# Raw edges and source numbers loaded ahead of the gathers, and extra rows split into two fp32r parts

## Chip, cores and metric

The kernel runs on one core of a Trainium2 chip. The metric is the device time of one execution in microseconds (us); three executions of the kernel before took 1023.86, 1024.82 and 1029.19 us, with a median of 1024.82. The engines are TensorE (PE; its weight loads are PEld), VectorE (DVE), ScalarE (ACT), GpSimd (POOL) and SyncE (SP), each with its own instruction stream; they meet at semaphores.

## What is computed

A graph convolution over 6250 nodes with 256 features and 206250 directed edges (100000 pairs in both directions, and a loop at each node, in an order sorted by target), followed by a mixture of two of eight feed-forward experts. Cut to what matters here:

```python
def _L0_gnn_ref(x, edge_index, k_centers, W, b, prelu_a):
    loop = arange(N)
    src, dst = concatenate([edge_index[0], loop]), concatenate([edge_index[1], loop])
    deg = segment_sum(ones_like(dst), dst, num_segments=N)
    dinv = rsqrt(deg)
    norm = dinv[src] * dinv[dst]
    h = x @ W
    out = segment_sum(h[src] * norm[:, None], dst, num_segments=N) + b
    return where(out > 0, out, prelu_a * out)

x = x + _L0_gnn_ref(_layernorm(x), edge_index, 7, W, b, prelu_a)
x = x + _L0_ffn_ref(_layernorm(x)[None], ...)[0]    # top 2 of 8 experts, gelu, layer norm
```

What this study is about is the segment sum: for each target node, the sum of the rows of `h` (scaled by `dinv`) of all its source nodes.

## The kernel before

The nodes lie in T = 49 blocks of 128. A prologue of some 90 us makes the table `tab`: 49 tiles of scaled rows of `h`, each row held as a high and a low fp32r part (2 x 256 columns), so that fp32r matmuls with both parts add up to nearly full precision. Two kinds of blocks follow.

**Dense blocks** (41, the list DENSE): the block's edges become a 6272-column matrix of counts `adj`, how often each source is a neighbour of each target, and 49 matmuls with `tab` (L2005) give the block's sums. The counts are made from the block's raw edges. POOL loads the raw edges of two blocks at once by an indirect DMA (`load_edges`, L755) into one of two slots of `raw`, DVE takes source and target apart (`decode`), TensorE turns the result (`turn_edges`), ScalarE keeps it (`keep_edges`). Then in four steps s = 0 to 3, DVE makes one-hots (`hot_step(b, s)`: hot_src and hot_key at L1012), TensorE multiplies them into counts (`count_edges(b, s)`, L1981) and ScalarE casts these into `adj` (`keep_counts(b, k, s)`, L1720, two casts for a step). hot_src and hot_key have two buffers, so DVE can be one step ahead.

**Gathered blocks** (8, the list GATHERED: 10, 15, ... 45): they have no counts. POOL fetches their rows from `h_rows`, a copy of the table in DRAM, in SUMMED = 35 indirect DMAs (`fetch_round`, L815), one for each of the first 35 edges of 128 nodes. Every five rounds make a group; groups after the first are added to the first by an accumulating DMA (`add_group`, L828), and DVE adds up the rest (`add_partials`, L1270). Edges beyond the 35th of a node are the "extra rows": POOL fetches 2 x 128 of them (`load_extra_rows`, L785) and TensorE adds them to their nodes by a one-hot matmul in fp32 (`sum_extra`, L2018). The sources of both come from lists that POOL loads first: `load_node_src` (L766), of which DVE makes row numbers in `node_rows`, and `load_extra_src` (L774).

TensorE's order is written out by hand in `window(i)`, one window for each dense block: for each step s it counts step s of the block after (b = i + 1), then multiplies a quarter of `adj` of this block with `tab`. Where the block is the one after a gathered block, `sum_extra` follows the third quarter. DVE's order is `rows_of(b)`: hot_step(b, 0), then the gathered block's `add_extra` if the block b - 2 follows a gathered block, `decode` if b is odd, hot_step(b, 1), and so on with the norms and sums (`x1_sum`, `x1_stats`, `x1_norm`) of the block multiplied before; `add_partials` stands at its end. ScalarE's order is `counts(b)`. POOL goes through the windows too: at window i it issues at most a raw load (for i odd), a node_src load, and eight rounds of fetches (PACE); a raw load waits for its slot, thus for DVE's decode. Ahead of the windows, POOL loads three raw slots, two node_src and all extra_src, and adds the low parts of the table to `h_rows` (`add_low_rows`, L798) once SP has stored the high parts of that piece (L631). SP then stores each finished block `x1` (L634) and reloads `x` for the block after the next (L636), in the order of blocks.

Of the kernel before, what the change touches and what calls it, by code (L numbers as in the profile page):

```python
# [6 lines left out]
ALU = mybir.AluOpType  # L7
# [44 lines left out]
GFIRST, GCYCLE = 10, 5  # L52
FETCH_FROM, PACE = 2, 8
# [17 lines left out]
def gnn_ffn_kernel(nc, a, out, E):  # L71
# [36 lines left out]
    GATHERED = list(range(GFIRST, T - 3, GCYCLE))  # L108
# [26 lines left out]
    N_STARTS = N_KEYS + len(LISTED)  # L135
    TABLE_PARTS = ((0, 8), (HELD, 32), (8, 16), (32, 40), (16, HELD), (40, T))
    LAST = (ND - 1) % 2
    assert DENSE[ND - 3:] == [T - 3, T - 2, T - 1] and ROWS <= HALF
    assert len(LISTED) == 1 and BOTH == P and SUMMED < P and T * P > N

    def rounds(i):

        at = (i - FETCH_FROM) * PACE
        return [divmod(j, SUMMED) for j in range(max(0, at), min(at + PACE, NGATH * SUMMED))]

    def rows_listed_at(m):
        return 2 * m - 2
# [14 lines left out]
    h_table = nc.dram_tensor("h_table", (T * P, 2 * D), F32, kind="Internal").ap()  # L162
    h_rows = nc.dram_tensor("h_rows", (T * P, D), F32, kind="Internal").ap()

    with ExitStack() as ctx:
# [110 lines left out]
        room = tenants(ROOM_AT, ADJ_AT)  # L276
# [18 lines left out]
        node_src = room("node_src", [P, 2, SUMMED], I32)  # L295
# [139 lines left out]
        node_src_in = [sem(f"node_src_in{k}") for k in range(2)]  # L435
# [12 lines left out]
        extra_row_in = [sem(f"extra_row_in{k}") for k in range(2)]  # L448
# [155 lines left out]
        def _(sp):  # L604
# [85 lines left out]
        def _(pool):  # L690
# [57 lines left out]
            with pool.If(is_dense(pool)):  # L748
# [11 lines left out]

                def load_node_src(m):

                    k = m % 2
                    if m >= 2:
                        pool.wait_ge(node_row_made, m - 1)
                    g.indirect_dma_start(  # L766
                        out=node_src[:, k, :], out_offset=None,
                        in_=src[0:(EDGES // SUMMED + 4) * SUMMED].rearrange("(r s) -> r s", s=SUMMED),
                        in_offset=bass.IndirectOffsetOnAxis(ap=node_starts[:, m:m + 1], axis=1),
                        bounds_check=last_src).then_inc(node_src_in[k], 16)  # L770

                def load_extra_src(m, c):

                    g.indirect_dma_start(  # L774
                        out=extra_src[:, c, m:m + 1], out_offset=None, in_=src[0:EDGES + P * U].rearrange("(r o) -> r o", o=1),
                        in_offset=bass.IndirectOffsetOnAxis(ap=extra_edge[:, c, m:m + 1], axis=0),
                        bounds_check=last_extra).then_inc(extra_src_in, 16)

                def load_extra_rows(m):

                    k = m % 2
                    if m >= 2:
                        pool.wait_ge(extra_summed, m - 1)
                    for c in range(CHUNKS):
                        g.indirect_dma_start(  # L785
                            out=extra_row[:, k, c, :], out_offset=None, in_=h_rows,
                            in_offset=bass.IndirectOffsetOnAxis(ap=extra_src[:, c, m:m + 1], axis=0),
                            bounds_check=last_row).then_inc(extra_row_in[k], 16)
# [12 lines left out]
                def fetch_round(m, r):  # L801
# [8 lines left out]
                    else:  # L810
                        n = group_number(m, group)
                        into, landed = fetched[:, n % FETCHED, r % WIDE, :], fetched_in[n % FETCHED]
# [18 lines left out]
                for q in range(3):  # L831
                    load_edges(q)
# [1361 lines left out]
```

## Time and profile before

| what | value |
|---|---|
| median of three runs (lowest, highest) | 1024.82 us (1023.86, 1029.19) |
| the profiled execution | 1025.88 us |
| its span in the profile | 1024.4 us |
| mean granted TensorE clock | 0.987 of full speed |
| prologue, dense phase, feed-forward | to about 91 us, to about 717 us, the rest |

The profile is taken from one execution. The share of busy time of an engine is a mean over stages with different limits; a group of instructions has the mean duration of one, and what ended the idle time before it ("<-DVE hot_key" means: waited until DVE had written hot_key). Matmuls are pipelined, so a matmul's own duration is longer than the distance to the next.

### The profile page before, as it was taken

How to read it: one execution, taken by the hardware profiler on the slowest of the kernel's cores; microseconds unless marked ns; L12 is line 12 of the kernel's file. 1: busy time of each engine (PE TensorE's matmuls, PEld its weight loads, DVE VectorE, ACT ScalarE, POOL GpSimd, SP SyncE). 2: the span in 40 equal slices, each digit the busy share in tenths (PEclk: the TensorE clock that was granted, in tenths of full speed). 3: DMA queues.
4: the chain of work that ended last, by engine and by line, in shares of the span. 5: the costliest groups of instructions: out<-in, count | busy, mean ns of one | idle time of the engine just before them, and what ended most of it. 6: DMA issues, size and time to landing. Idle time of an engine off the chain costs nothing.

```text
span 1024.4 us, 20188 instructions
## 1 busy us (share of the span) xinstructions
PE 981.2 (96%) x6916; PEld 831.5 (81%) x6917; DVE 845.5 (83%) x1737; ACT 508.5 (50%) x998; POOL 550.8 (54%) x510
## 2 busy tenths in 40 slices
PE   8899999999999999999997997989899999999996
PEld 7677788888888788888885876878799999999996
DVE  6988888889999899998984977966777887878786
ACT  6585444444444444444442443433764647474641
POOL 4074288788887888878887887842001111111111
PEclk9999999999999999999998998999999999999998
DMA  9059847656657566676655765656201111111101
GB/s 304 24 131 271 141 121 164 156 140 149 151 144 167 140 162 148 151 166 152 149 139 145 174 152 144 156 127 232 74 32 47 47 46 46 46 46 46 46 21 36
DMA packets 68512, 126.37 MB, mean 123 GB/s; under 512 B 10084, under 2 KB 49262, under 8 KB 68430
## 3 DMA queue, kind: packets, MB, share of 16 engines
q0 software_dynamic: 32448, 90.88, 38.0%
q1 hardware_dynamic: 35982, 34.40, 10.6%
q8 instruction: 50, 0.82, 0.3%
q14 instruction: 32, 0.26, 0.1%
HBM read 68.12 MB, written 25.67 MB: 92 GB/s over the span
## 4 chain that ended last, share of the span: by engine, by line
PE 47%; POOL 28%; issue 9%; DMA 7%; DVE 6%; ACT 2%; DVEq 0%; ACTq 0%; POOLq 0%; SPq 0%
POOL fetched L815 19%; PE banks L2005 13%; PE banks L2116 13%; PE banks L2130 8%; DMA partial<-fetched 4%; PE banks L2135 4%; PE banks L1981 3%; POOL partial L815 3%; POOL partial L828 3%; PE banks L1843 3%; POOL raw L755 2%; DMA partial<-h_rows,node_row 1%; POOL extra_row L785 1%; DVE hot_src L1012 1%; DVE hot_key L1012 1%
## 5 line engine op out<-in xcount | busy, mean ns | idle before, releaser
L2005 PE MATMUL banks<-tab,adj 128*128 128x512 f32 x2009 | 505.4, 401 | 1.3 <-ACT adj L1725 1.3
L2005 PEld LDWEIGHTS banks<-tab,adj 128*128 128x128 f32 x2009 | 369.2, 190 | 73.9 <-DVE tab L1129 1.5
L1720 ACT CAST adj<-banks 128x784 fp32r<-128x784 f32 x320 | 247.9, 817 | 347.2 <-PE banks L1981 319.2
L815 POOL DMA_INDIRECT fetched<-h_rows,node_row x240 | 313.3, 1305 | 78.3 <-issue 68.0
L1012 DVE TENSOR_TENSOR hot_src<-iota_src,turned 128x2048 bf16<-128x2048 bf16 x164 | 199.9, 1219 | 37.0 <-PE banks L1981 29.5
L1981 PEld LDWEIGHTS banks<-hot_key,hot_src 128*128 128x128 bf16 x2560 | 124.8, 98 | 56.4 <-issue 31.2
L1981 PE MATMUL banks<-hot_key,hot_src 128*128 128x98 bf16 x2560 | 149.0, 210 | 14.5 <-DVE hot_key L1012 13.2
L1012 DVE TENSOR_TENSOR hot_key<-iota_key,turned 128x1568 bf16<-128x1568 bf16 x164 | 158.8, 968 | 0.0
L2130 PE MATMUL banks<-W2s,gh 128*128 128x512 f32 x384 | 137.4, 399 | 0.6 <-DVE pre L1538 0.6
L1771 ACT ACTIVATE gh<-banks,b1e 128x384 fp32r<-128x384 f32 (+1 forms) x136 | 78.3, 576 | 88.9 <-PE banks L2116 88.7
L2135 PE MATMUL banks<-W2s,gl 128*128 128x256 f32 x392 | 110.0, 281 | 0.0
L2116 PE MATMUL banks<-zTh,W1h 128*128 128x384 f32 (+1 forms) x272 | 90.6, 335 | 2.2 <-ACT W1h L1777 2.1
L2116 PE MATMUL banks<-zTl,W1h 128*128 128x384 f32 (+1 forms) x272 | 90.3, 334 | 0.0
L904 POOL TENSOR_TENSOR rstdf<-vare,neg_half 128x1 f32 (+1 forms) x49 | 28.7, 586 | 112.9 <-DVE vare L1544 112.9
L2130 PEld LDWEIGHTS banks<-W2s,gh 128*128 128x128 f32 x384 | 72.1, 188 | 16.6 <-DVE pre L1538 0.9
L914 POOL DMA_DIRECT2D x1f<-x_dram x14 | 10.7, 764 | 133.5 <-DVE x1b L1526 133.5
L1773 ACT ACTIVATE gf<-banks,b1e 128x384 f32<-128x384 f32 (+1 forms) x136 | 78.4, 576 | 2.2 <-DVE gl L1516 2.0
L1516 DVE TENSOR_TENSOR gl<-gf,gh 128x384 fp32r<-128x384 f32 (+1 forms) x136 | 66.8, 538 | 14.7 <-ACT gf L1773 14.1
L2135 PEld LDWEIGHTS banks<-W2s,gl 128*128 128x128 f32 x392 | 74.1, 189 | 0.0
L2116 PE MATMUL banks<-zTh,W1l 128*128 128x384 f32 (+1 forms) x272 | 68.6, 333 | 0.0
L755 POOL DMA_INDIRECT raw<-in_pairs,starts x21 | 27.3, 1300 | 61.4 <-issue 38.6
L2116 PEld LDWEIGHTS banks<-zTh,W1h 128*128 128x128 f32 x272 | 51.6, 190 | 3.7 <-issue 3.0
(259 smaller groups left out, 1148.1 us busy)
## 6 DMA issues: line engine op xcount, KB each, us to landing
partial<-fetched POOLq DMA_DIRECT2D x48, 640.0 KB
xin<-in_x SPq DMA_DIRECT2D x49, 128.0 KB
x_dram<-x SPq DMA_DIRECT2D x49, 128.0 KB
x1f<-x_dram POOLq DMA_DIRECT2D x16, 384.0 KB, 3.8
out<-res SPq DMA_DIRECT2D x48, 128.0 KB, 1.7
h_rows<-tab SPq DMA_DIRECT2D x5, 1024.0 KB, 15.2
h_rows<-tab POOLq DMA_DIRECT2D x5, 1024.0 KB
W1a<-in_W POOLq DMA_DIRECT2D x8, 512.0 KB, 5.7
```

The costliest lines, as they stand in the source:

```text
L755: g.indirect_dma_start(out=raw[:, k, :, :].rearrange("r p s -> r (p s)"), out_offset=None, in_=pairs[0:EDGES + P, :].rearrange("(r p) s -> ...
L815: g.indirect_dma_start(out=into, out_offset=None, in_=h_rows, in_offset=bass.IndirectOffsetOnAxis(ap=node_row[:, m, r:r + 1], axis=0), bou ...
L1012: return v.tensor_tensor(hot, numbers.rearrange("p (o n) c -> p o n c", o=1).to_broadcast([P, b, n, c]), values.rearrange("p (b o c) -> p ...
L1516: v.tensor_tensor(gl[:, k, c, 0:n], gf[:, c % GF, 0:n], gh[:, k, c, 0:n].bitcast(F32), ALU.subtract).then_inc(gl_made, 1)
L1720: s.copy(adj[k][:, :].rearrange("p (q n) -> p q n", n=P)[:, :, at:at + 2 * BANK_NODES].rearrange("p q (b n) -> p q b n", b=2), bank_pairs[ ...
L1771: s.activation(gh[:, k, c, 0:n], h1_ps[c % 4][:, 0:n], ACT.Gelu, bias=bias).then_inc(g_made, 1)
L1773: s.activation(gf[:, c % GF, 0:n], h1_ps[c % 4][:, 0:n], ACT.Gelu, bias=bias).then_inc(g_made, 1)
L1981: last = mm(adj_ps[g][:, j * KEYS:(j + 1) * KEYS], hot_src[:, kk, c // PAIR, :, c % PAIR], hot_own[kk][:, c // PAIR, :, c % PAIR], start=( ...
L2005: last = mm(acc[k][:, :], adj[k][:, q * P:(q + 1) * P], tab[:, q, :], start=(at == 0), stop=(at == T - 1), skip_group_check=True)
L2116: last = mm(h1_ps[c % 4][:, 0:n], w[:, e, q, f * P:(f + 1) * P], z[:, k, q, 0:n], start=(i == 0), stop=(i == len(terms) - 1))
L2130: mm(y[:, 0:2 * D], gh[:, k, c, m * P:(m + 1) * P], W2s[:, c // KF, c % KF, :, :].rearrange("p h d -> p (h d)"), start=(c == 0), stop=Fals ...
L2135: last = mm(y[:, 0:D], gl[:, k, c, m * P:(m + 1) * P], W2h[:, c // KF, c % KF, :], start=False, stop=(c == CF - 1), skip_group_check=True)
```

## The change

Three things change together.

First, POOL's order. After the first three, raw edges are not loaded window by window into their slots. POOL gathers them ahead, 18 loads in three batches of six (BATCHED), into a new SBUF area `staging` (`stage_edges`); SP stores each batch to a DRAM tensor `staged` (`keep_staged`), between its stores of the table, and brings each slot back in its own loop over blocks when the slot is free. All eight node_src are loaded at once, straight into `node_row`. The fetches then run without PACE, block after block. The extra rows of block m are fetched after its round 29 (EXTRA_AFTER) instead of its last round 34.

Second, the extra rows have one buffer instead of two. ScalarE casts them to a high fp32r part (`high_extra`, in `counts(b)` behind the first step's casts), DVE subtracts it to get the low part in place (`split_extra`, in `rows_of(b)` behind hot_step(b, 0)), and TensorE multiplies the one-hot by both parts, four fp32r matmuls of 256 columns instead of two fp32 ones.

Third, the first gathered block is 9 instead of 10; `node_rows(m)` stands at b = m + 1; the last gathered block's `add_partials` moves from the end of a window behind the first one-hot of the next.

```diff
@@ constants
+EXTRA_AFTER = 29
-GFIRST, GCYCLE = 10, 5
-FETCH_FROM, PACE = 2, 8
+GFIRST, GCYCLE = 9, 5
+DIRECT, BATCHED = 3, 6
-    GATHERED = list(range(GFIRST, T - 3, GCYCLE))
+    GATHERED = [GFIRST] + list(range(GFIRST + GCYCLE + 1, T - 3, GCYCLE))
+    STAGED = [range(at, min(at + BATCHED, NP)) for at in range(DIRECT, NP, BATCHED)]
     def rows_listed_at(m):
-        return 2 * m - 2
+        return m + 1
+    staged = nc.dram_tensor("staged", (NP, BOTH, 2 * P), I32, kind="Internal").ap()
+        staging = tenants(STAGING_AT, ADJ_AT)("staging", [P, BATCHED, 2 * P], I32)
-        extra_row = room("extra_row", [P, 2, CHUNKS, D])
-        hot_extra = room("hot_extra", [P, CHUNKS, P])
+        extra_row = room("extra_row", [P, CHUNKS, D], F32R)
+        extra_high = room("extra_high", [P, CHUNKS, D], F32R)
+        hot_extra = room("hot_extra", [P, CHUNKS, P], F32R)
@@ SP
+                def keep_staged(b):
+                    sp.wait_ge(raw_staged, (b + 1) * 16 * BATCHED)
+                    for i, q in enumerate(STAGED[b]):
+                        sp.dma_start(staged[q], staging[:, i, :]).then_inc(raw_kept, 16)
+                keep_staged(0)
                 for d in range(2):
                     sp.dma_start(xin[:, d, :], x[d * P:(d + 1) * P, :]).then_inc(tile_by_sp[d], 16)
                 for i, (lo, hi) in enumerate(TABLE_PARTS):
...
+                    if i == 2:
+                        keep_staged(1)
+                keep_staged(2)
                 for d in range(T):
...
+                    q = DIRECT + DENSE.index(d) // 2 if d in DENSE and DENSE.index(d) % 2 == 0 else NP
+                    if q < NP:
+                        if q == DIRECT:
+                            sp.wait_ge(raw_kept, (NP - DIRECT) * 16)
+                        sp.wait_ge(raw_free, q + 1)
+                        sp.dma_start(raw[:, q % 2, :, :].rearrange("r p s -> r (p s)"), staged[q]).then_inc(raw_back[q % 2], 16)
@@ POOL
                 def load_extra_rows(m):
-                    if m >= 2:
-                        pool.wait_ge(extra_summed, m - 1)
+                    if m:
+                        pool.wait_ge(extra_summed, m)
...
+                for q in STAGED[0]:
+                    stage_edges(q)
-                for m in range(2):
+                for m in range(NGATH):
                     load_node_src(m)
+                for i in range(2):
+                    add_low_rows(i)
+                pool.wait_ge(raw_kept, 16 * BATCHED)
+                for q in STAGED[1]:
+                    stage_edges(q)
...
+                for i in range(4, len(TABLE_PARTS)):
                     add_low_rows(i)
+                pool.wait_ge(raw_kept, 32 * BATCHED)
+                for q in STAGED[2]:
+                    stage_edges(q)
                 pool.wait_ge(h_summed, 16 * len(TABLE_PARTS))
-                for i in range(ND):
-                    if i % 2 and i + 5 < ND:
-                        load_edges((i + 5) // 2)
-                    for m in range(2, NGATH):
-                        if i == rows_listed_at(m):
-                            load_node_src(m)
-                    for m, r in rounds(i):
+                for m in range(NGATH):
+                    for r in range(SUMMED):
                         fetch_round(m, r)
...
-                        if r == SUMMED - 1:
+                        if r == EXTRA_AFTER:
                             load_extra_rows(m)
@@ DVE
+                def split_extra(m):
+                    dve.wait_ge(extra_high_made, m + 1)
+                    v.tensor_tensor(extra_row[:, :, :], extra_row[:, :, :].bitcast(F32), extra_high[:, :, :].bitcast(F32), ALU.subtract).then_inc(extra_low_made, 1)
...
                     hot_step(b, 0)
+                    if DENSE[b - 1] - 1 in GATHERED:
+                        split_extra(GATHERED.index(DENSE[b - 1] - 1))
                     if beside:
+                        if m == NGATH - 1:
+                            add_partials(m)
                         add_extra(m)
                     if b % 2 and b + 1 < ND:
                         decode((b + 1) // 2)
                     hot_step(b, 1)
@@ ACT
+                def high_extra(m):
+                    act.wait_ge(extra_row_in, (m + 1) * 16 * CHUNKS)
+                    if m:
+                        act.wait_ge(extra_summed, m)
+                    s.copy(extra_high[:, :, :], extra_row[:, :, :].bitcast(F32)).then_inc(extra_high_made, 1)
...
                         keep_counts(b, k, s_)
+                        if s_ == 0 and DENSE[b - 1] - 1 in GATHERED:
+                            high_extra(GATHERED.index(DENSE[b - 1] - 1))
@@ PE
-                    pe.wait_ge(extra_row_in[m % 2], (m // 2 + 1) * 16 * CHUNKS)
+                    pe.wait_ge(extra_low_made, m + 1)
...
                     for c in range(CHUNKS):
-                        last = mm(extra_ps, hot_extra[:, c, :], extra_row[:, m % 2, c, :], start=(c == 0), stop=(c == CHUNKS - 1), skip_group_check=True)
+                        for i, part in enumerate((extra_high, extra_row)):
+                            last = mm(extra_ps, hot_extra[:, c, :], part[:, c, :], start=(c + i == 0), stop=(c == CHUNKS - 1 and i == 1), skip_group_check=True)
```

## Rows read from the trace of the kernel before

**Rows 1.** The page, part 1: each engine's busy time, share of the span, instructions.
```profile
PE 981.2 (96%) x6916; PEld 831.5 (81%) x6917; DVE 845.5 (83%) x1737; ACT 508.5 (50%) x998; POOL 550.8 (54%) x510
```

**Rows 2.** Busy us by stretch: PE, PEld, DVE, ACT, POOL; granted clock, DMA share, GB/s.
```profile
450.00:500.00 50.00, 50.00 (x393) 40.57 (x392) 44.18 (x77) 21.47 (x35) 40.88 (x35) 1.00 0.63 156
...
600.00:650.00 50.00, 43.03 (x319) 34.66 (x318) 37.28 (x66) 18.83 (x32) 40.04 (x34) 0.93 0.60 146
```

**Rows 3.** The page, part 4: the chain that ended last, by line.
```profile
POOL fetched L815 19%; PE banks L2005 13%; PE banks L2116 13%; PE banks L2130 8%; DMA partial<-fetched 4%; PE banks L2135 4%; PE banks L1981 3%; POOL partial L815 3%; POOL partial L828 3%; PE banks L1843 3%; POOL raw L755 2%; DMA partial<-h
```

**Rows 4.** Waits, longest in total first: us, times, longest.
```profile
DVE partial L1270 <- DMA partial<-fetched: 32.5, 4, 12.6
```

**Rows 5.** Timeline of PE (start us, us, instruction, count, idle before), 424 to 695 us.
```profile
424.69 1.02 PE L2018 MATMUL banks<-extra_row,hot_extra 128*128 128x256 f32 x4
...
483.95 1.02 PE L2018 MATMUL banks<-extra_row,hot_extra 128*128 128x256 f32 x4
...
489.37 2.98 PE L2005 MATMUL banks<-tab,adj 128*128 128x512 f32 x12
...
492.19 0.92 PE L1981 MATMUL banks<-hot_key,hot_src 128*128 128x98 bf16 x16
...
682.20 1.10 PE L2018 MATMUL banks<-extra_row,hot_extra 128*128 128x256 f32 x4 [0.74 <-issue]
...
689.17 0.92 PE L1981 MATMUL banks<-hot_key,hot_src 128*128 128x98 bf16 x16 [2.07 <-DVE hot_key L1012]
...
689.91 4.59 PE L2005 MATMUL banks<-tab,adj 128*128 128x512 f32 x12
...
694.35 0.91 PE L1981 MATMUL banks<-hot_key,hot_src 128*128 128x98 bf16 x16
```

**Rows 6.** One stretch after an idle time of PE, columns as in rows 2.
```profile
690.00:694.40 4.40, 4.40 (x15) 3.27 (x14) 4.26 (x9) 1.34 (x2) 0.79 (x2) 0.61 0.00 0
```

**Rows 7.** Timeline of POOL: the wait ahead, the first gather, the last accumulation.
```profile
119.53 2.04 POOL L755 DMA_INDIRECT raw<-in_pairs,starts  x1 [20.11 <-DMA h_rows<-tab]
...
123.24 1.10 POOL L815 DMA_INDIRECT partial<-h_rows,node_row  x1 [0.30 <-issue]
...
679.80 1.02 POOL L828 DMA_DIRECT2D partial<-fetched  x1
```

**Rows 8.** Line 755 alone: min/median/max ns, first and last start.
```profile
L755 POOL DMA_INDIRECT raw<-in_pairs,starts x21: 1008/1080/2157, 45.9 to 646.8; - x21
```

**Rows 9.** Timeline of SP's queue: the store of block 2.
```profile
140.93 0.34 SPq L634 DMA_DIRECT2D x_dram<-x  x1
```

**Rows 10.** Timeline of DVE, PE and ACT around block 25, 410 to 444 us.
```profile
410.53 0.22 DVE L1215 TENSOR_SCALAR blk_i<-raw 128x128 int32<-128x128 int32 x1
...
411.65 1.22 DVE L1012 TENSOR_TENSOR hot_src<-iota_src,turned 128x2048 bf16<-128x2048 bf16 x1
...
413.87 0.92 PE L1981 MATMUL banks<-hot_key,hot_src 128*128 128x98 bf16 x16
...
414.51 1.69 ACT L1720 CAST adj<-banks 128x784 fp32r<-128x784 f32 x2 [2.02 <-issue]
...
415.33 1.23 DVE L1012 TENSOR_TENSOR hot_src<-iota_src,turned 128x2048 bf16<-128x2048 bf16 x1 [0.98 <-PE banks L1981]
...
417.43 0.92 PE L1981 MATMUL banks<-hot_key,hot_src 128*128 128x98 bf16 x16
...
431.23 1.23 DVE L1012 TENSOR_TENSOR hot_src<-iota_src,turned 128x2048 bf16<-128x2048 bf16 x1 [0.20 <-PE banks L1981]
...
441.16 0.97 DVE L1012 TENSOR_TENSOR hot_key<-iota_key,turned 128x1568 bf16<-128x1568 bf16 x1
...
443.92 0.92 PE L1981 MATMUL banks<-hot_key,hot_src 128*128 128x98 bf16 x16
```

**Rows 11.** Lines 1777 and 1463 alone, columns as in rows 8.
```profile
L1777 ACT CAST W1h<-W1a x4: 601/616/618, 725.5 to 728.8; 128x512 fp32r x4
...
L1463 DVE TENSOR_TENSOR W1l<-W1a,W1h x4: 682/687/692, 726.3 to 729.7; 128x512 fp32r<-128x512 f32 x4
```

More of the change, by code:

```diff
@@ L138, in gnn_ffn_kernel @@
     assert DENSE[ND - 3:] == [T - 3, T - 2, T - 1] and ROWS <= HALF
[L139 to L144, printed above, removed]
+    assert BOTH == P and SUMMED < P and T * P > N
     def rows_listed_at(m):
-        return 2 * m - 2
+        return m + 1
     def group_number(m, group):
@@ L434, in gnn_ffn_kernel @@
         h_summed = sem("h_summed")
-        node_src_in = [sem(f"node_src_in{k}") for k in range(2)]
+        node_src_in = sem("node_src_in")
+        raw_staged = sem("raw_staged")
+        raw_kept = sem("raw_kept")
+        raw_back = [sem(f"raw_back{k}") for k in range(2)]
         node_row_step = sem("node_row_step")
@@ L447, in gnn_ffn_kernel @@
         extra_src_in = sem("extra_src_in")
-        extra_row_in = [sem(f"extra_row_in{k}") for k in range(2)]
+        extra_row_in = sem("extra_row_in")
+        extra_high_made = sem("extra_high_made")
+        extra_low_made = sem("extra_low_made")
         hot_extra_made = sem("hot_extra_made")
@@ L759, in load_edges, with stage_edges @@
                         bounds_check=last_edge).then_inc(raw_in[k], 16)
+                def stage_edges(q):
+                    g.indirect_dma_start(
+                        out=staging[:, (q - DIRECT) % BATCHED, :], out_offset=None,
+                        in_=pairs[0:EDGES + P, :].rearrange("(r p) s -> r (p s)", p=P),
+                        in_offset=bass.IndirectOffsetOnAxis(ap=starts[:, q:q + 1], axis=1),
+                        bounds_check=last_edge).then_inc(raw_staged, 16)
                 def load_node_src(m):
-                    k = m % 2
@@ L772, in load_extra_src @@
[L772 to L782, printed above, removed]
-                        pool.wait_ge(extra_summed, m - 1)
+                        bounds_check=last_src).then_inc(node_src_in, 16)
@@ L784, in load_extra_rows, with load_extra_src @@
+                def load_extra_src(m):
                     for c in range(CHUNKS):
                         g.indirect_dma_start(
-                            out=extra_row[:, k, c, :], out_offset=None, in_=h_rows,
+                            out=extra_src[:, c, m:m + 1], out_offset=None, in_=src[0:EDGES + P * U].rearrange("(r o) -> r o", o=1),
+                            in_offset=bass.IndirectOffsetOnAxis(ap=extra_edge[:, c, m:m + 1], axis=0),
+                            bounds_check=last_extra).then_inc(extra_src_in, 16)
@@ L787, in load_extra_rows @@
+                def load_extra_rows(m):
+                    if m == 0:
+                        pool.wait_ge(extra_src_in, 16 * CHUNKS * NGATH)
+                    if m:
+                        pool.wait_ge(extra_summed, m)
+                    for c in range(CHUNKS):
+                        g.indirect_dma_start(
+                            out=extra_row[:, c, :].bitcast(F32), out_offset=None, in_=h_rows,
                             in_offset=bass.IndirectOffsetOnAxis(ap=extra_src[:, c, m:m + 1], axis=0),
-                            bounds_check=last_row).then_inc(extra_row_in[k], 16)
+                            bounds_check=last_row).then_inc(extra_row_in, 16)
@@ L811, in fetch_round @@
                         n = group_number(m, group)
+                        if n == 0 and r % WIDE == 0:
+                            pool.wait_ge(raw_kept, 48 * BATCHED)
                         into, landed = fetched[:, n % FETCHED, r % WIDE, :], fetched_in[n % FETCHED]
@@ L1912, in _ @@
                 for c in range(CHUNKS):
-                    mm(cum_ps[:, EXTRA_EDGE + c * NGATH:EXTRA_EDGE + (c + 1) * NGATH], total[:, :], before[:, 0, blocks],
-                       start=(c == 0), stop=True, skip_group_check=True)
+                    at_c = EXTRA_EDGE + c * NGATH
+                    mm(cum_ps[:, at_c + slots.start:at_c + slots.stop], total[:, :], before[:, 0, blocks],
+                       start=(c == 0 and slots.start == 0), stop=True, skip_group_check=True)
             for m in range(NGATH):
```

38 lines of the change are left out of this document (18 added, 20 removed).

## Prediction

> **What bounds the kernel now.** I read the page first. TensorE is busy 96% of the span, with VectorE (DVE) at 83% and GpSimd (POOL) at 54% [rows 1], but this average covers stages with different limits, so I cut the span into stretches of 50 us. From 450 to 500 TensorE has no idle time at all; from 600 to 650 it loses 7 us, and its granted clock dips to 0.93 [rows 2]. The chain that ended last says who is late there: its largest item is POOL issuing the gathers at line 815, 19% of the span [rows 3]. In the list of waits the stall appears as DVE waiting in add_partials (L1270) for the last accumulating DMA: 32.5 us in four waits [rows 4]. TensorE idles behind it because DVE makes the one-hots (hot_src, hot_key) that TensorE counts with.
>
> The price of that stall is read from the instants at which TensorE multiplies the extra rows (L2018), once for each of the eight gathered blocks. An undisturbed cycle of four windows takes 483.95 - 424.69 = 59.26 us. The last three cycles take 682.20 - 483.95 = 198.25 us, against 3 x 59.26 = 177.78: 20.5 us lost. After the last multiplication, the second counting step begins 12.15 us later (694.35) instead of 8.24 (492.19 after 483.95): 3.9 more. Together **24.4 us** are lost to late gathers; the rest of this stage is TensorE's own pace. Part of the 3.9 is clock: after an idle time of 2.07 us the next twelve matmuls took 4.59 us instead of 2.98 [rows 5], and the granted clock of that stretch was 0.61, so mostly the lower of its two levels, 1.2 and 2.4 GHz [rows 6].
>
> **The change, part by part. 1: raw edges and source numbers ahead of the gathers.** POOL's gathers run from 123.24 to 679.80 us, 556.6 in all [rows 7]. Between them stand 17 of the 21 loads of raw edges, and five of the eight of node_src. A raw load takes 1.08 us (1.0 to 2.2) [rows 8], and about 0.3 lies between two issues; at about 1.5 each, 22 of them are some 33 us. Without them the gathers take about 523 us, 65 for each block instead of 69.6. Ahead of them POOL now issues 18 staged loads and six more of node_src, at 1.4 each 34 us. There it had sat idle for 20.1 us, waiting for the table in DRAM [rows 7]; if that covers what it can, the gathers start 13.5 us later, at 137; with all covered at 123, with nothing covered at 157. SP stores each staged batch between its table parts, so a part can wait for POOL and POOL for that part, which is why I don't take the low end. The last group is added some 7 us after the last gather, at 137 + 523 + 7 = 667, or 687 at the worst; DVE will want it at about 690 or later (part 2). So the 24.4 us go, at either end.
>
> The staging also holds SP: its stores and reloads of x begin only when the third batch is stored, at about 137 to 140 us. Before, DVE finished block 2 with its reload just before 140.93 [rows 9]. That is a tie: 0 to 5 us, of which I take 0.5. Three more small DVE instructions and two small matmuls in the listing of the blocks give 0.3 at most. Together **+0.8**.
>
> **2: the split of the extra rows.** This is the part with a new wait, and its place decides. split_extra stands in rows_of(b) between hot_step(b, 0) and hot_step(b, 1), and waits for high_extra, which ScalarE does behind keep_counts(b, k, 0). That cast needs the counts of step (b, 0), which TensorE makes from hot_step(b, 0). So far DVE has run a step ahead: for block 25 it began hot_step(b, 1) at 411.65, before TensorE began to count step (b, 0) at 413.87 [rows 10]. With the split it can begin only after that count. From the count's start: both casts end at 416.20, 2.33 us on; high_extra is a 128x512 cast, 0.616 [rows 11], and ends at 2.95; the subtraction is the same operation as W1l <- W1a, W1h, 0.687 [rows 11]; with 0.2 for two handovers it ends at 3.8. What is queued behind it on DVE: in odd b (seven of the eight blocks) decode, 411.65 - 410.53 = 1.12, then hot_step(b, 1), 1.22 + 0.97 less the overlap of 0.1. TensorE can count step (b, 1) at 3.8 + 1.1 + 2.1 + 0.1 = 7.1 us, and would have at 417.43 - 413.87 = 3.56 [rows 10]. **It stalls 3.5 us**, and 2.4 in the one even b.
>
> Does DVE's later slack repay it? hot_step(b, 1) begins 4.9 us after the count instead of 2.2 before it: 7.1 late. Up to the first one-hot of window b + 2, whose hot_key ends at 442.13, DVE had idle times of 0.98 and 0.20 us, and it was then 1.79 us ahead of TensorE's 443.92 [rows 10]. That returns about 2.9, so by DVE's work TensorE is 4.2 us late there. By its own work it is late by the stall of 3.5, plus 1.6 if the clock dips as it did after the idle 2.07 us, less what the new multiplication saves: the old one is busy 1.02 us; four fp32r matmuls of half the width of those of which twelve fill 2.82 us (489.37 to 492.19) take 0.47 [rows 5]; with overlaps I take 0.4, between 0 and 0.6. That is 4.7. The later of the two counts, not their sum: 4.2 to 4.7, taken as 4.5 (4.2 for the even b). Bounds for one block: 3.0 without a dip and with the whole saving, 6.2 with a dip twice as long. Eight blocks: 7 x 4.5 + 4.2 = **+35.7** (24 to 50).
>
> With one buffer instead of two for extra_row, POOL waits at r = 29 for the previous block's multiplication; at 65 us a block against TensorE's 59.26 + 4.5 it arrives there after it: 0. The last add_partials, moved behind a one-hot, gives nothing once POOL is early.
>
> **3: sum.** Against the profiled execution, 1025.9 (its span is 1024.4; the median of three runs is 1024.8, 1.1 lower): 1025.9 - 24.4 + 0.8 + 35.7 = 1038.0, or 1037 against the median. TensorE's stall changes owner: DVE's wait for late gathers gives way to DVE's wait for ScalarE.
>
> The Trainium skill ("Perfetto Trace Analysis", Identifying the Most-Contended Engine) says that the engine with the highest occupancy is the one to optimize first. By that rule alone POOL's shorter work would bring nothing and only the 0.4 a block saved on TensorE would count: about 1022. The stretch from 600 to 650 speaks against it.
>
> **The rivals.** *Covered split:* the one-hots reach TensorE in time, because ScalarE or DVE gets to the split earlier than I read. Then 1024.8 - 24.4 + 0.8 = 1001, or 998 with the saving: faster by over 2%. For it: DVE idles for TensorE in quiet windows. Against it: the cast of step (b, 0) ended 2.4 us after hot_step(b, 1) was complete. The kernel is faster if the wait costs less than 2.4 us for a block. *Small price:* no dip of the clock, and DVE's slack repays more: 2.9 us for a block, 1025, no change. *Held SP:* the reload of x or of raw edges comes late after the staging and costs 10 us at the start: 1047. *No relief:* the gathers were not what TensorE waited for, nothing of the 24.4 comes back, and the split costs nothing either: 1022.
>
> **How the numbers follow.** Chances: the forecast 0.69, own range 1028 to 1047; held SP 0.07; small price 0.11; covered split 0.11; no relief 0.02. This kernel's measurement can tell about 0.5%, 5 us, from no change. Faster: covered split, 0.11. Same: small price, no relief and the forecast's low end, 0.15. Slower: 0.74. A range from 1021 to 1048 leaves out the covered split and a part of held SP.
>
> **What would show it.** DVE's wait for partial <- fetched (L1270) is gone. The subtraction waits some 6 us for ScalarE, eight times. TensorE idles 3 to 4 us before the counting matmuls of step (b, 1) in those windows, put down to DVE's hot_key, with a granted clock below 0.8 just after. Multiplications of extra rows are 63 to 64 us apart. POOL finishes its gathers before 675 us. I am wrong if they are 59 us apart (the split is covered), or if POOL is still named in the chain after 500 us.

## The result, and the profile after

The changed kernel takes 1038.41 us (median of four runs, 1034.5 to 1041.57) against 1025.9 for the kernel before beside it (four runs, 1023.86 to 1029.19): a ratio of 1.0117, with a 95% interval of 1.0065 to 1.0169. It is slower, by about 12 us; 1037 was forecast. The profiled execution of after took 1035.68 us, its span 1034.2, so between the two profiled spans lie 9.8 us.

The page of after, part 1 (busy time, share of the span, instructions) and part 4 (the chain that ended last, by line):

```profile
PE 980.3 (95%) x6920; PEld 829.9 (80%) x6921; DVE 848.0 (82%) x1749; ACT 509.5 (49%) x1006; POOL 552.6 (53%) x511
...
PE banks L2060 33%; PE banks L2172 12%; PE banks L2036 9%; PE banks L2186 8%; PE banks L2191 4%; DVE hot_src L1045 3%; DVE hot_key L1045 3%; POOL extra_src L802 2%; POOL staging L785 2%; POOL h_rows L827 1%; PE banks L1897 1%; DMA staging<-in_pairs,starts 1%; ACT adj L1765 1%; DMA h_rows<-tab 1%; PE banks L2007 1%
```

No engine's total moved by more than 3 us against [rows 1], so the page's first part can't tell why 10 us were lost. The chain can: the gathers, at the head of [rows 3] with 19%, are not in it any more. In their place stand TensorE's own matmuls, and between them DVE's one-hots (L1045). The waits of after say what the one-hots wait for (us in total, times, longest):

```profile
DVE extra_row L1305 <- ACT extra_high L1778: 55.8, 8, 7.0
...
PE banks L2036 <- DVE hot_key L1045: 32.4, 15, 6.5
...
DVE x L1215 <- DMA xin<-in_x: 10.2, 1, 10.2
```

The wait of [rows 4] is gone. DVE now waits eight times for ScalarE's high part, 7.0 us each, and once, for 10.2 us, for a block of x. TensorE waits for the one-hots (hot_key) 15 times. The timeline of TensorE, around the one wait at the start and around three of the eight splits (start us, us, instruction, count, idle before):

```profile
152.44 1.49 PE L2036 MATMUL banks<-hot_key,hot_src 128*128 128x98 bf16 x16 [6.46 <-DVE hot_key L1045]
153.71 4.40 PE L2060 MATMUL banks<-tab,adj 128*128 128x512 f32 x12
157.95 0.93 PE L2036 MATMUL banks<-hot_key,hot_src 128*128 128x98 bf16 x16
...
437.69 0.91 PE L2036 MATMUL banks<-hot_key,hot_src 128*128 128x98 bf16 x16 [2.87 <-DVE hot_key L1045]
...
444.93 0.28 PE L2074 MATMUL banks<-extra_high,hot_extra 128*128 128x256 f32 x1
...
464.62 0.92 PE L2036 MATMUL banks<-hot_key,hot_src 128*128 128x98 bf16 x16 [0.67 <-DVE hot_key L1045]
...
493.83 0.92 PE L2036 MATMUL banks<-hot_key,hot_src 128*128 128x98 bf16 x16
...
500.42 0.91 PE L2036 MATMUL banks<-hot_key,hot_src 128*128 128x98 bf16 x16 [2.87 <-DVE hot_key L1045]
...
501.26 4.59 PE L2060 MATMUL banks<-tab,adj 128*128 128x512 f32 x12
505.69 0.92 PE L2036 MATMUL banks<-hot_key,hot_src 128*128 128x98 bf16 x16
...
509.25 0.28 PE L2074 MATMUL banks<-extra_high,hot_extra 128*128 128x256 f32 x1
...
697.39 0.28 PE L2074 MATMUL banks<-extra_high,hot_extra 128*128 128x256 f32 x1
```

Three of these rows answer to [rows 5]: the multiplication of extra rows that stood at 424.69 now stands at 444.93, that of 483.95 at 509.25, that of 682.20 at 697.39. After runs late by 20.2, then 25.3, and at the end by 15.2 us: it loses on the way to the fifth gathered block, while the kernel before keeps its pace, and gets some of it back while the kernel before waits for its late gathers.

The split itself, in the timelines of ScalarE and DVE, columns as above:

```profile
494.48 1.53 ACT L1765 CAST adj<-banks 128x784 fp32r<-128x784 f32 x2 [2.02 <-PE banks L2036]
495.89 0.63 ACT L1778 CAST extra_high<-extra_row 128x512 fp32r<-128x512 f32 x1
...
496.55 0.69 DVE L1305 TENSOR_TENSOR extra_row<-extra_row,extra_high 128x512 fp32r<-128x512 f32 x1 [6.97 <-ACT extra_high L1778]
...
498.26 1.22 DVE L1045 TENSOR_TENSOR hot_src<-iota_src,turned 128x2048 bf16<-128x2048 bf16 x1
499.40 0.97 DVE L1045 TENSOR_TENSOR hot_key<-iota_key,turned 128x1568 bf16<-128x1568 bf16 x1
```

This is the whole chain of one stall. TensorE counts at 493.83; ScalarE keeps the counts until 496.0 and casts the extra rows until 496.5; only then can DVE subtract; the decoding of the next edges (not shown) and the two one-hots come behind it, and TensorE, ready at 497.55, counts again at 500.42. The Trainium skill ("Perfetto Trace Analysis", Tensor Engine Instruction) calls DVE's execution queue a strict FIFO; the rows agree: hot_src, which needs nothing of the split, starts 1.0 us behind the subtraction's end.

### The profile page after: what moved, and what is told of

Same layout as the page of the kernel before. It is cut to its first block, busy times and chain, and to the rows that moved or that the text cites. A ratio compares the mean times of both kernels' runs of the same rounds, so it can differ in the third digit from the quotient of the medians.

```text
span 1034.2 us, 20261 instructions
## 1 busy us (share of the span) xinstructions
PE 980.3 (95%) x6920; PEld 829.9 (80%) x6921; DVE 848.0 (82%) x1749; ACT 509.5 (49%) x1006; POOL 552.6 (53%) x511
## 4 chain that ended last, share of the span: by engine, by line
PE 70%; DVE 13%; issue 5%; POOL 5%; ACT 3%; DMA 3%; SPq 1%; DVEq 0%; ACTq 0%; POOLq 0%
PE banks L2060 33%; PE banks L2172 12%; PE banks L2036 9%; PE banks L2186 8%; PE banks L2191 4%; DVE hot_src L1045 3%; DVE hot_key L1045 3%; POOL extra_src L802 2%; POOL staging L785 2%; POOL h_rows L827 1%; PE banks L1897 1%; DMA staging<-in_pairs,starts 1%; ACT adj L1765 1%; DMA h_rows<-tab 1%; PE banks L2007 1%
## 5 line engine op out<-in xcount | busy, mean ns | idle before, releaser
L1765 ACT CAST adj<-banks 128x784 fp32r<-128x784 f32 x320 | 244.6, 817 | 340.1 <-PE banks L2036 340.0
L846 POOL DMA_INDIRECT fetched<-h_rows,node_row x240 | 305.0, 1271 | 81.9 <-issue 64.4
L1045 DVE TENSOR_TENSOR hot_src<-iota_src,turned 128x2048 bf16<-128x2048 bf16 x164 | 199.5, 1216 | 15.2 <-PE banks L2036 15.0
L1045 DVE TENSOR_TENSOR hot_key<-iota_key,turned 128x1568 bf16<-128x1568 bf16 x164 | 158.6, 967 | 0.0
L846 POOL DMA_INDIRECT partial<-h_rows,node_row x40 | 51.0, 1275 | 15.2 <-issue 11.5
```

The lines of the kernel that those rows point to most:

```text
L846: g.indirect_dma_start(out=into, out_offset=None, in_=h_rows, in_offset=bass.IndirectOffsetOnAxis(ap=node_row[:, m, r:r + 1], axis=0), bou ...
L1045: return v.tensor_tensor(hot, numbers.rearrange("p (o n) c -> p o n c", o=1).to_broadcast([P, b, n, c]), values.rearrange("p (b o c) -> p ...
L1765: s.copy(adj[k][:, :].rearrange("p (q n) -> p q n", n=P)[:, :, at:at + 2 * BANK_NODES].rearrange("p q (b n) -> p q b n", b=2), bank_pairs[ ...
```

## The experiments

A "behind" of a step means its place in the written order of DVE's work. Each ratio is to runs of the kernel before on the same chip; the kernels themselves did not all run on one chip, so where two of them are compared the ratios are the safer numbers. Unless it is said otherwise a kernel computes everything that the change computes.

**e1: the split later.** split_extra moves behind the third one-hot of the window.

```diff
                     hot_step(b, 0)
-                    if DENSE[b - 1] - 1 in GATHERED:
-                        split_extra(GATHERED.index(DENSE[b - 1] - 1))
...
                     hot_step(b, 2)
+                    if DENSE[b - 1] - 1 in GATHERED:
+                        split_extra(GATHERED.index(DENSE[b - 1] - 1))
```

> split_extra moves from behind hot_step(b, 0) to behind hot_step(b, 2); nothing else changes. Theory (the wait): the loss is the place where DVE waits for ScalarE, not the subtraction. DVE's wait of 56 us for extra_high falls to under 5, TensorE's stalls of 2.87 us before step (b, 1) vanish, the multiplications are again some 59 us apart. That returns some 28 us; a few come back as late gathers, since the last accumulations at about 608 and 670 us then meet TensorE at about 604 and 667. Time 1008 to 1014 us. Rival (the work): 0.69 us more of DVE work in windows that are already full delays the one-hots wherever it stands; 1032 to 1040 us.

Measured: 1013.72 us, ratio 0.9864 (0.9824 to 0.9904). The place alone turns a change that loses 12 us into one that gains 14. In the timeline of TensorE:

```profile
375.68 0.28 PE L2074 MATMUL banks<-extra_high,hot_extra 128*128 128x256 f32 x1
...
434.57 0.28 PE L2074 MATMUL banks<-extra_high,hot_extra 128*128 128x256 f32 x1
...
621.03 1.49 PE L2036 MATMUL banks<-hot_key,hot_src 128*128 128x98 bf16 x16 [4.30 <-DVE hot_key L1045]
```

The first two are 58.89 us apart, 0.37 less than the undisturbed cycle of before (59.26): the split costs TensorE nothing here, and the fp32r parts save the 0.4 that was taken for them. But at the faster pace the gathers are late again (the row at 621.03; DVE waits for them three times, 11.5 us in all).

**e2: SP free at the start.** SP stores its third staged batch in its loop over blocks, behind the reload of block 3.

```diff
-                keep_staged(2)
                 for d in range(T):
...
+                    if d == 1:
+                        keep_staged(2)
```

> SP stores the third staged batch behind block 1's store and reload instead of ahead of all blocks; the reloads of raw edges wait for the two batches issued before. Theory: the idle 6.46 us of TensorE at 152 us, with the slow clock behind it 8.6 us, is SP's order; block 2's reload is issued at about 112 us instead of 143. DVE's wait for xin (10.2 us) is gone, and the split's stalls stay as they are. 1026 to 1031 us. Rival (traffic): the reload is late since the DMA engines are full of staging and accumulation; then the wait stays and so does the time, 1034 to 1040 us.

Measured: 1031.52 us, ratio 1.0035 (1.0006 to 1.0064), 6.9 us below the change. DVE's wait for xin and the idle time at 152 us are gone, the stalls of 2.87 us stay. By the ratios the hold of SP was worth 5 to 8 us (1.0035 against 1.0117 here and 1.0088 in e10). In the profiles the first multiplication of extra rows comes 145.97 us after the start of the dense stage, against 154.39 in the change: 8.4 us. The kernel is still no faster than the one before.

**e3: no split.** The loads ahead stay; the extra rows are multiplied in fp32 from the one buffer, as in the kernel before.

```diff
-                    if DENSE[b - 1] - 1 in GATHERED:
-                        split_extra(GATHERED.index(DENSE[b - 1] - 1))
...
-                        for i, part in enumerate((extra_high, extra_row)):
-                            last = mm(extra_ps, hot_extra[:, c, :], part[:, c, :], start=(c + i == 0), stop=(c == CHUNKS - 1 and i == 1), skip_group_check=True)
+                        last = mm(extra_ps, hot_extra[:, c, :], extra_row[:, c, :], start=(c == 0), stop=(c == CHUNKS - 1), skip_group_check=True)
```

> The split is undone: TensorE multiplies the extra rows in fp32 from the one buffer, with no cast and no subtraction; the rest of the change stays. Theory (the wait): as with the split placed later, 1008 to 1016 us, since two parts cost little by themselves. Rival (the work): at least 5 us faster than the split placed later.

Measured: 1008.44 us, ratio 0.982 (0.9782 to 0.9859). So without the split what is left of the change is worth some 19 us. Most of that is put down here to the loads ahead; they were not run without the third part of the change, with PACE or with the old place of the extra rows, so how much each of these adds is not shown. Page part 1 of e3, and the timeline of TensorE:

```profile
PE 975.5 (97%) x6919; PEld 827.2 (82%) x6921; DVE 846.7 (84%) x1741; ACT 504.7 (50%) x998; POOL 557.9 (55%) x511
...
371.96 1.03 PE L2069 MATMUL banks<-extra_row,hot_extra 128*128 128x256 f32 x4
...
431.23 1.03 PE L2069 MATMUL banks<-extra_row,hot_extra 128*128 128x256 f32 x4
```

The cycle is 59.27, as in the kernel before. POOL is busy for 557.9 us, 7 more than in [rows 1]: the gain is not less work on POOL, but when it is done. Against e1 the medians differ by 5.3 us, which by its number meets the rival (at least 5). The cycles say that this isn't the rival's work on DVE: undisturbed they are 58.89 in e1, shorter than here. The two profiled spans differ by 7.6 us. Of these 3.9 lie before the dense stage, which began at 90.71 us in e1 and 86.78 in e3 (last section); behind it e1 loses more to late gathers: its last two cycles are 59.92 and 65.77, those of e3 59.27 and 60.11. Whether the split adds to that lateness is not shown.

**e4: the cast twice.** ScalarE does high_extra two times, the second behind the first.

```diff
+                    s.copy(extra_high[:, :, :], extra_row[:, :, :].bitcast(F32)).then_inc(extra_high_once, 1)
+                    act.wait_ge(extra_high_once, m + 1)
                     s.copy(extra_high[:, :, :], extra_row[:, :, :].bitcast(F32)).then_inc(extra_high_made, 1)
```

> ScalarE does high_extra twice, the second after the first, and DVE waits for the second. Theory (the wait): the cast lies on the chain from ScalarE's casts to hot_step(b, 1), so each of the eight stalls grows by one cast and a handover, 0.63 + 0.1 to 0.2 us: 2.87 becomes about 3.65, and the time grows by 5 to 8 us, to 1040 to 1046. Rival (the work): ScalarE is half idle and DVE does no more than before; no change.

Measured: 1045.6 us, ratio 1.0181 (1.0143 to 1.0219), 7.2 us above the change. One of the stalls:

```profile
509.75 1.10 PE L2039 MATMUL banks<-hot_key,hot_src 128*128 128x98 bf16 x16 [3.52 <-DVE hot_key L1046]
```

A stall now has 3.52 us instead of 2.87, longer by a cast (0.63). ScalarE has half of its time free, and yet each 0.63 us of it is paid in full and with more behind it: 7.2 / 8 = 0.9 for a block. What is more is clock: in this profile slow matmuls follow five of the seven longer stalls, in that of the change three.

**e5: both e1 and e2.**

```diff
-                keep_staged(2)
...
+                    if d == 1:
+                        keep_staged(2)
...
                     hot_step(b, 2)
+                    if DENSE[b - 1] - 1 in GATHERED:
+                        split_extra(GATHERED.index(DENSE[b - 1] - 1))
```

> The split behind hot_step(b, 2) and SP's third batch behind block 1, together. Theory: with the split moved, POOL's gathers are again what ends last: they start at about 138 to 143 us, run about 520 us, and their last accumulations land some 5 to 8 us after TensorE could use them. TensorE then gains 8 us at the start and gives it back at the sixth to eighth gathered block; 0 to 3 us better than the split moved alone, 1009 to 1014 us. Rival (the savings add): 8 us better, 1003 to 1007 us.

Measured: 1015.73 us, ratio 0.9875 (0.9853 to 0.9897), a little above the range of the theory, and no better than e1. The 7 us of e2 are not there. The wait of the kernel before is back:

```profile
DVE partial L1314 <- DMA partial<-fetched: 26.3, 4, 9.9
```

TensorE sits idle for 9.34, 4.29 and 4.33 us behind it. What it saves at the start it waits for at the end, because the last gathers set the pace; in this execution their run was also 7 us longer than in e1 (538.6 against 531.3).

**e6: the split one step later.** As e1, but behind the second one-hot.

```diff
                     hot_step(b, 1)
+                    if DENSE[b - 1] - 1 in GATHERED:
+                        split_extra(GATHERED.index(DENSE[b - 1] - 1))
```

> split_extra moves only one step on, behind hot_step(b, 1), so that DVE still waits for ScalarE, but with one more step's one-hots already made. Theory (the wait costs only where it is not covered): DVE waits some 3 us eight times, 26 us in all instead of 56, hot_step(b, 2) is complete at 6.6 us after the count of step (b, 0) began, and TensorE wants it at 7.2; stalls of at most 1 us for a block; 1011 to 1020 us. Rival (any wait of DVE costs TensorE): about half of the loss stays, 1022 to 1028 us.

Measured: 1011.34 us, ratio 0.9845 (0.9823 to 0.9866). The waits and the timeline of TensorE:

```profile
DVE extra_row L1305 <- ACT extra_high L1778: 27.8, 8, 3.5
...
450.78 0.92 PE L2036 MATMUL banks<-hot_key,hot_src 128*128 128x98 bf16 x16 [0.55 <-DVE hot_key L1045]
```

DVE still waits 3.5 us for each split, and TensorE loses only 0.55: with the one-hots of step (b, 1) handed over first, TensorE has a step to do while DVE waits. In the change 7.0 us of waiting cost 3.6 us a block; here 3.5 us cost 0.3 (the multiplications are 59.6 apart, against 59.26). In this profile DVE doesn't wait for gathers once; what is left is SP's hold, an idle time of 5.01 us before 150.98.

**e7: the split alone.** The kernel before, with its loads and gathers as they were, and the split with one buffer for the extra rows added in its place behind hot_step(b, 0).

```diff
                     hot_step(b, 0)
+                    if DENSE[b - 1] - 1 in GATHERED:
+                        split_extra(GATHERED.index(DENSE[b - 1] - 1))
...
-                        last = mm(extra_ps, hot_extra[:, c, :], extra_row[:, m % 2, c, :], start=(c == 0), stop=(c == CHUNKS - 1), skip_group_check=True)
+                        for i, part in enumerate((extra_high, extra_row)):
+                            last = mm(extra_ps, hot_extra[:, c, :], part[:, c, :], start=(c + i == 0), stop=(c == CHUNKS - 1 and i == 1), skip_group_check=True)
```

> The kernel before with the split alone, in the place that the change gives it, with its one buffer; raw edges, gathers and SP as before. Theory (stalls overlap): the split slows TensorE to some 63 us a cycle, so that POOL, at 69 us a block, is late only at the last block or not at all; the two losses cover each other and do not add: 1028 to 1034 us. Rival (they add): 1026 + 28 = 1050 to 1056 us.

Measured: 1030.76 us (ten runs), ratio 1.0039 (1.0017 to 1.0062). The stalls are there (2.87 to 3.00 us, 61.0 us of waiting on DVE in all), and they cost almost nothing in the end: at some 63 us a block TensorE comes closer to POOL's 69.6 and waits for it less. With 29 us for the split (next section) and none of the 24.4 for late gathers the time would be 4.6 above that of the kernel before; 2.6 were measured. The profiled execution, at 1040.48 us the slowest of the ten, has one long stall at the end:

```profile
692.44 1.49 PE L1999 MATMUL banks<-hot_key,hot_src 128*128 128x98 bf16 x16 [8.73 <-DVE hot_key L1014]
```

In it ScalarE waits 5.8 us for the last block's extra rows, so there POOL was late once more. The median leaves little room for that in the other executions, but none of them was profiled.

**e8: no split and SP free.** The edits of e3 and e2.

```diff
-                keep_staged(2)
...
-                    if DENSE[b - 1] - 1 in GATHERED:
-                        split_extra(GATHERED.index(DENSE[b - 1] - 1))
...
+                    if d == 1:
+                        keep_staged(2)
```

> The first part of the change alone with SP's third batch behind block 1, and no split. Theory: as bound by POOL as the two mendings together, 1006 to 1012 us; TensorE has no idle 6 us at 152 us, and waits for gathers at the last two or three blocks instead. Rival (the savings add): 1000 us.

Measured: 1007.35 us, ratio 0.9835 (0.9789 to 0.9881), the same as e3 within its interval. The chain that ended last in e8, by line:

```profile
POOL fetched L849 19%; PE banks L2170 12%; PE banks L2184 9%; PE banks L2059 7%; DMA partial<-fetched 7%; PE banks L2189 4%; POOL partial L849 4%; POOL partial L862 3%; DMA h_rows<-tab 2%; PE banks L1896 2%; POOL extra_src L805 2%; DMA fetched<-h_rows,node_row 2%; PE banks L2035 2%; POOL extra_row L817 2%; DMA partial<-h_rows,node_row 1%
```

The gathers lead it again, as in [rows 3]: with the stalls of the change and SP's hold gone, POOL is the limit.

**e9: the split one step later and SP free.** The edits of e6 and e2.

```diff
-                keep_staged(2)
...
+                    if d == 1:
+                        keep_staged(2)
...
                     hot_step(b, 1)
+                    if DENSE[b - 1] - 1 in GATHERED:
+                        split_extra(GATHERED.index(DENSE[b - 1] - 1))
```

> The split behind hot_step(b, 1), and SP stores its third staged batch only after the reload of block 3; nothing is left out. Theory: the idle time of TensorE at 151 us is gone as in e8, and the split costs 0.6 us a block as in e6, but the gathers still run 514 to 522 us and start near 138, so what is saved at the start comes back as a wait for late gathers (some 3 to 9 us over the last blocks): 1006 to 1013 us, within 5 of e6 and e8. Rival: the savings add, no wait for late gathers: 1001 to 1005.

Measured: 1012.0 us (1003.28 to 1013.56), ratio 0.9823 (0.9778 to 0.9868): no better than e6 by the medians, with one execution in the rival's range. The late gathers are there: 5.6 us of DVE's waiting and one stall of TensorE of 4.40 us. But in this profile the gathers started at 143.32 us and not near 138, in an execution whose dense stage began 4.8 us later than in that of e6 (last section); so it isn't shown that what was saved at the start is what is paid here.

**e10: the change again.** The changed kernel without an edit, beside 14 runs of the kernel before.

> The change itself, timed again beside more runs of the kernel before, since split alone (e7) was timed on another chip. Theory: staging does not pay as long as the split stalls TensorE, so it stays 5 to 13 us above the kernel before, and above e7's 1030.8: 1034 to 1041. Rival: the gap between the change and e7 was one of chips and of the slow clock at 40 to 50 us: 1029 to 1033.

Measured: 1038.31 us (ten runs), ratio 1.0088 (1.0061 to 1.0115). It stays above e7 by 7.5 us in the medians and 5 in the ratios, whose intervals just touch. With e3 and e7 this makes a table of two by two, in ratios to the kernel before:

| | raw edges as before | raw edges ahead, with the rest of the change |
|---|---|---|
| no split | 1 | 0.982 (e3) |
| split | 1.0039 (e7) | 1.0117, 1.0088 (e10) |

If the parts added up, both would give 0.986; they give 1.009 to 1.012, some 25 us more. Each part hides behind the other's loss: without the split the right-hand column saves some 19 us, with it it costs 5 to 8, because TensorE, stalled by the split, hardly waits for POOL any more, and only the hold of SP is left.

## Why the prediction was right

The time was right, and so was the mechanism of the two large terms: the late gathers go, and the split stalls TensorE through DVE's wait for ScalarE. Its sum was not as good as its result: the start was 5.9 us too small and the split 6.7 us too large. That these two cancel is luck.

**The late gathers go: right.** Gathers start at 137.68 (137 was taken) and the last group's addition is issued at 665.35 (667), in the timeline of POOL:

```profile
137.68 1.59 POOL L846 DMA_INDIRECT partial<-h_rows,node_row  x1 [3.35 <-DMA h_rows<-tab]
...
665.35 0.98 POOL L859 DMA_DIRECT2D partial<-fetched  x1 [3.14 <-DMA fetched<-h_rows,node_row]
```

All of the 24.4 us that the kernel before loses from its fifth block on come back in after. They do so in part because the split slows TensorE: without it (e3) DVE still waits for gathers twice, 8.2 us, and some 19 us are saved. From the rule of the Trainium skill that was weighed ("Perfetto Trace Analysis", Identifying the Most-Contended Engine) the prediction had worked out 1022 and no gain from POOL, by shares of the whole span; e3 shows the gain while TensorE, at 95 to 97%, stays the busiest engine. It was right to cut the span into stretches.

**The start: the term of 0.8 was mis-sized; it measured 6.7.** The dense stage began 1.7 us earlier than in the profile of before (85.73 against 87.47); why is open, and other executions of kernels with the same loads began it later (last section). Then SP's hold cost 8.4: 6.46 us of idle time at 152.44, and 1.95 more because the next twelve matmuls ran at the lower clock (157.95 - 152.44 = 5.51, against 3.56 for this step before). The step that failed is "That is a tie". SP's queue and DVE show why:

```profile
139.51 2.86 SPq L634 DMA_DIRECT2D staged<-staging  x6
142.41 0.43 SPq L650 DMA_DIRECT2D x_dram<-x  x1
142.88 0.45 SPq L652 DMA_DIRECT2D xin<-in_x  x1
...
148.57 0.43 DVE L1215 TENSOR_TENSOR x<-xin,agg 128x256 f32<-128x256 f32 x1 [10.19 <-DMA xin<-in_x]
```

In the kernel before the same reload was issued 31 us earlier:

```profile
111.83 0.66 SPq L636 DMA_DIRECT2D xin<-in_x  x1
```

The prediction let SP's stores and reloads "begin" at 137 to 140 and set that beside the time at which DVE was done with the block. It left out the six stores that SP issues first (2.9 us), the store of x1 before the reload, and the time from the reload's issue to DVE's use of it, 148.57 - 142.88 = 5.7. This is the rival "held SP", which had 0.07 and a price of 10 us: its mechanism came true, at 8.4, and only the error in the split kept the time from its 1047. e2 takes the hold away and gets 6.9 us back in the medians.

**The split: 35.7 forecast, 29 measured.** Through the last multiplication after is 15.2 us late. Of that the start makes 6.7, and the kernel before has lost 20.5 by then [rows 5]: 15.2 - 6.7 + 20.5 = 29.0, 3.6 a block instead of 4.5. The last six cycles alone give 63.1 - 59.26, or 3.8 a block. The chain was as described, shorter by 0.6: a stall of 2.87 and not 3.5 (1.77 in the one even b). Two handovers were taken at 0.2, and the subtraction starts 0.03 after the cast ends; the casts of the counts took 1.53 us where [rows 10] has 1.69. e4 makes the chain longer by one cast and the stall grows by 0.65, and in e1 and e6 TensorE has other steps to count meanwhile and the stall is gone, or 0.55: so the stall is this chain's.

That the two debts don't add but the later counts was right, and it can be seen in the blocks, which alternate. Windows of the two blocks shown above, from the step that ends the stall (busy us of PE, PEld, DVE, ACT, POOL; granted clock, DMA share, GB/s):

```profile
437.70:441.40 3.70, 3.70 (x31) 3.02 (x32) 3.59 (x8) 1.80 (x3) 3.10 (x3) 1.00 0.80 168
500.40:505.60 5.20, 5.18 (x30) 4.13 (x30) 5.06 (x10) 1.80 (x3) 4.32 (x4) 0.67 0.35 91
```

At 500.40 the granted clock is 0.67 in the mean of the stretch, so for a part of it at the lower of its two levels (1.2 and 2.4 GHz), TensorE is late by its own slow matmuls (4.59 us for twelve instead of 2.99), and DVE catches up meanwhile: no second stall. At 437.70 there is no dip, and DVE's debt shows as a second stall of 0.67 at 464.62. The prediction put a dip into every block. Multiplications are 64.3 and 61.9 us apart in turn, 63.1 in the mean (63 to 64 was forecast).

**The rest.** After the last multiplication the kernel before loses 3.9 us more, which leaves 15.2 - 3.9 = 11.3; the spans differ by 9.8. Of the 1.5 between, 0.4 are saved by the last multiplication itself: the first matmuls behind the dense stage stand at 716.44 before and 727.37 after, 10.9 apart. The other 1.1 lie in the stages behind, and I have not followed them. The sum with the measured terms is 1025.9 - 24.4 + 6.7 + 29.0 - 1.5 = 1035.7, the profiled execution's time; it has to close, since 29.0 and 1.5 are themselves differences, and it proves nothing by closing.

**The rivals.** "Covered split" fell by its place, not by its idea: e1 and e6 are what it describes, at 1013.7 and 1011.3, and e3 and e8 (1008.4, 1007.4) have the lowest medians of all that ran, below both kernels. None has its 1001 as a median: POOL becomes the limit (e5, e8, e9), or SP's hold stays (e1, e3, e6). "Small price" asked for no dip of the clock and 2.9 us a block; dips came in every other block and it was 3.6. "No relief" fell with e3.

**What stays open.** POOL's run of gathers, from the first gather to the issue of the last addition, is the limit of the versions that have neither the stalls nor SP's hold, and it varies from kernel to kernel (526 us in e8, 527 in e9, 539 in e5, with the same gathers). Why was not found. Nor was it tried to make the gathers themselves fewer.

## What to carry to other kernels

Before you move work between engines, find in the trace how far the waiting engine runs ahead of the one that feeds it, and put the wait behind the work that someone else is waiting for: the same subtraction cost 29 us in one place and some 3 us one step later (0.3 a block), though its engine still waited. Two edits that each remove or add a wait on the same path don't add: price each on the kernel as the other leaves it, since a stall that slows the consumer hides a late producer. When a store is put into a queue that also carries reloads, count for the reload everything issued before it and its landing, not the moment at which the queue is free.

## What the runs showed of the hardware that was not expected

**The granted clock after equal idle times.** In after TensorE's idle time of 2.86 or 2.87 us before step (b, 1) is followed by a dip of the clock in one block and by none in the next, through seven blocks in strict turn (their multiplications are 64.3 and 61.9 us apart). What engine and DVE did in the 10 us before differed little (PE busy 7.53 and 7.55 of 10.4 us ahead of the two rows shown above), and what decides was not found. Nor does the length of the idle time decide alone: in e4, after 3.55 us of it, twelve matmuls took 2.99 us at 383.18, with a granted clock of 1.00, and 4.56 us at 574.72, after 3.52 us, with one of 0.68.

**The clock before the dense stage.** Between 40 and 50 us, with TensorE busy throughout, the granted clock was anything from 0.67 to 1.00. The window of e9, columns as above:

```profile
40.00:50.00 10.00, 10.00 (x73) 8.22 (x73) 6.71 (x31) 3.86 (x13) 0.88 (x1) 0.67 0.01 2
```

The same window of e10:

```profile
40.00:50.00 10.00, 10.00 (x90) 8.63 (x89) 9.81 (x59) 6.55 (x24) 2.28 (x2) 1.00 0.10 30
```

The dense stage began at 90.47 us in the first and at 85.55 in the second, 4.9 us apart. Over all profiled executions there are two groups: it began at 89.7 to 90.9 with a clock of 0.67 or 0.73 (e1, e2, e4, e7, e9), and at 85.5 to 87.5 with 0.83 or 1.00 (the others). Within the second group the order is not the clock's: 87.47 with 1.00 (before), 85.73 with 0.83 (after). The ten times of e10 lie in two groups, 1033.6 to 1035.4 and 1038.3 to 1039.4, about as far apart. The mean granted clock of the whole span tells them apart, 0.988 in each of the four shorter ones and 0.978 to 0.985 in the six longer ones; where in the span it was lower is known for the one that was profiled only, so that the clock before the dense stage makes the groups is argued and not shown. With differences of 5 us at stake, as between e1, e3, e6 and e9, medians of few executions don't rank the kernels; the undisturbed cycles in the profiles, the same to 0.1 us within each kernel, say what a part costs TensorE.
